# A scatter-add that waits for the scatters of other experts only, with the counts taken from the walk table

### What is the reference?

```python
routing_probs = softmax(x @ gate_w.T)
topk_w, topk_idx = top_k(routing_probs, 4)
topk_w = topk_w / topk_w.sum(axis=-1, keepdims=True)
combine = (one_hot(topk_idx, 16) * topk_w[..., None]).sum(1)
shared = (silu(x @ sg.T) * (x @ su.T)) @ shared_down.T * sigmoid(x @ shared_gate_vec.T)
for e in range(16):
    h = silu(x @ wg[e].T) * (x @ wu[e].T)
    sparse = sparse + (h @ w_down[e].T) * combine[:, e:e+1]
out = residual + shared + sparse
```

### What was edited?

The one semaphore for landed scatters becomes two, one for even and one for odd tiles. Two new rows of the walk table hold, for each tile, how many even and how many odd tiles came before the first tile of its expert (times 16, plus 16 for the padding store). GpSimd reads both values into registers and waits for them in place of the full count. VectorE computes the two rows in slot 29 of the shared expert, and the multiplication by the tokens mask moves from slot 29 to slot 30. `take_row` gets a wait of its own, ScalarE waits on the semaphore of its buffer, and the end of the kernel waits for both semaphores.

```diff
+        def landings(eng, row, n):
+            return eng.snap(eng.value_load(walk[0:1, row, bass.ds(n, 1)], min_val=16, max_val=16 * (SLOT_COLS // 2 + 1)))
...
                 act.wait_ge(scatter_row_ready, n + 1)
-                at_least(act, scattered, n * 16)
+                if not isinstance(n, int) or n > 1:
+                    act.wait_ge(scattered[b], (n // 2 + 1) * 16)
+                    alone(act)
...
             def walk_experts():
+                then(v.tensor_tensor(grid, by_e(cum_e[:, 0, :]), by_s(tile_no[:, :]), ALU.is_le))
+
+            def walk_firsts():
+                then(v.tensor_tensor(grid, grid, by_e(per_e[:, 0, :]), ALU.mult))
+                then(v.tensor_reduce(flag[:, 3, :], grid, AX_X, ALU.add))
+                first, half, rest_of = (tiles_before[:, j, :] for j in range(3))
+                then(v.tensor_copy(first, flag[:, 3, :]))
+                then(v.tensor_scalar(half, first, 1, None, ALU.logical_shift_right))
+                then(v.tensor_tensor(rest_of, first, half, ALU.subtract))
+                then(v.tensor_scalar(walk[:, ODD_AT, :], half, 16.0, 16.0, ALU.mult, ALU.add))
+                then(v.tensor_scalar(walk[:, EVEN_AT, :], rest_of, 16.0, 16.0, ALU.mult, ALU.add))
                 then(v.tensor_tensor(grid, by_e(cum_e[:, 0, :]), by_s(tile_no[:, :]), ALU.is_le))
...
                 if s == 29:
                     walk_experts()
+                    walk_firsts()
+                if s == 30:
                     walk_with_tokens()
-                if s == 30:
                     walk_seq()
...
             def take_row(n, b):
+                if not isinstance(n, int) or n > 1:
+                    pool.wait_ge(scattered[b], (n // 2 + 1) * 16)
+                    alone(pool)
...
             def scatter(n, b):
+                even, odd = landings(pool, EVEN_AT, n), landings(pool, ODD_AT, n)
                 pool.wait_ge(y_ready, n + 1)
                 pool.wait_ge(scatter_row_ready, n + 1)
-                pool.wait_ge(scattered, (n + 1) * 16)
+                alone(pool)
+                pool.wait_ge(scattered[0], even)
+                alone(pool)
+                pool.wait_ge(scattered[1], odd)
                 alone(pool)
...
-                                        compute_op=ALU.add).then_inc(scattered, 16)
+                                        compute_op=ALU.add).then_inc(scattered[b], 16)
...
-            pool.wait_ge(scattered, (tiles + 1) * 16)
+            for b in range(2):
+                pool.wait_ge(scattered[b], (tiles // 2 + 1) * 16)
+                alone(pool)
```

More of the change, by code:

```diff
@@ L93, in build @@
         scatter_row = sb("scatter_row", [P, 2, 2], I32)
-        walk = sb("walk", [P, 5, SLOT_COLS], I32)
-        UNIT_AT, SPLIT_AT, LOAD_AT, NEXT_AT, MORE_AT = range(5)
+        walk = sb("walk", [P, 7, SLOT_COLS], I32)
+        UNIT_AT, SPLIT_AT, LOAD_AT, NEXT_AT, MORE_AT, EVEN_AT, ODD_AT = range(7)
+        tiles_before = sb("tiles_before", [P, 3, SLOT_COLS], I32)
         logits = sb("logits", [P, TILES, LOGITS], F32)
@@ L201, in build @@
         slots_init, slots_out, slots_in = sem("slots_init"), sem("slots_out"), sem("slots_in")
-        scattered = sem("scattered")
+        scattered = [sem("scattered0"), sem("scattered1")]
         consts, idents, passed, si_done = sem("consts"), sem("idents"), sem("passed"), sem("si_done")
@@ L1388, in _ @@
             pool.dma_start(h_dram[TOKENS:TOKENS + P, :], zeros[:, :]).then_inc(pad_out, 16)
-            pool.dma_start(out[TOKENS:TOKENS + P, :], zeros[:, :]).then_inc(scattered, 16)
+            halves = out[TOKENS:TOKENS + P, :].rearrange("(b p) h -> b p h", b=2)
+            for b in range(2):
+                pool.dma_start(halves[b], zeros[b * P // 2:(b + 1) * P // 2, :]).then_inc(scattered[b], 16)
             pool.dma_start(slots_dram.rearrange("(p s) c -> p s c", p=P), slot_tab[:, :, :]).then_inc(slots_init, 16)
```

### What did one profiled run look like?

How to read it: one execution, slowest core, us unless ns; L and a number is a source line. 1 busy time by engine, 2 the same in 40 slices (tenths; PEclk the granted TensorE clock), 3 DMA queues, 4 the chain that set the end, 5 groups by cost and what they waited for, 6 DMA issues and landing times.

```text
span 910.6 us, 19289 instructions
## 1 busy us (share of the span) xinstructions
PE 881.0 (97%) x4648; PEld 774.7 (85%) x4649; DVE 463.1 (51%) x955; ACT 397.2 (44%) x699; POOL 294.6 (32%) x374
## 2 busy tenths in 40 slices
PE   5999989999999999999999999999999999999994
PEld 3788868888888888888999999999999999999993
DVE  7877766447788654434533444435334444344221
ACT  4557464434333344424444454444444544445331
POOL 1000000000004776503444434444444444444442
PEclk9999999999999999999999999999999999999998
DMA  7732333422422273406756766667567666674442
GB/s 267 246 105 92 129 115 131 136 80 94 150 104 89 87 245 107 149 12 199 169 101 153 174 160 147 128 161 175 97 151 180 162 138 137 153 177 80 74 87 36
DMA packets 48356, 122.37 MB, mean 134 GB/s; under 512 B 8064, under 2 KB 8096, under 8 KB 48320
## 3 DMA queue, kind: packets, MB, share of 16 engines
q1 hardware_dynamic: 29440, 82.36, 26.8%
q0 software_dynamic: 18592, 39.04, 24.1%
q10 hardware_dynamic: 288, 0.52, 0.2%
HBM read 93.97 MB, written 27.94 MB: 134 GB/s over the span
## 4 chain that ended last, share of the span: by engine, by line
PE 92%; DVE 4%; DMA 1%; ACT 1%; issue 1%; POOL 0%; SPq 0%; ACTq 0%; POOLq 0%; DVEq 0%
PE ps_gu L1162 18%; PE ps_gu L1164 18%; PE ps_gu L1163 18%; PE ps_sy L1162 10%; PE ps_sy L1163 10%; PE ps_sy L1164 10%; PE ps_gu L1319 3%; PE ps_sy L1301 2%; PE ps_tr L1301 2%; DVE stats L630 1%; DMA acc_first<-in_x 1%; DVE wsh L723 1%; PE ps_tr L1173 1%; DMA out_rows<-y_ring,scatter_row 1%; ACT hn_ring L415 0%
## 5 line engine op out<-in xcount | busy, mean ns | idle before, releaser
L1162 PE MATMUL ps_gu<-weights,ht_hi 128*128 x576 | 198.1, 344 | 0.6 <-DVE act_buf L1105 0.6
L1163 PE MATMUL ps_gu<-weights,ht_hi 128*128 x576 | 186.3, 324 | 0.0
L1164 PE MATMUL ps_gu<-weights,ht_lo 128*128 x576 | 186.3, 323 | 0.0
L1430 POOL DMA_INDIRECT out_rows<-y_ring,scatter_row x72 | 114.3, 1588 | 210.6 <-ACT y_ring L569 147.0
L1099 DVE TENSOR_TENSOR at_lo<-ps_gu,at_hi 128x384 fp32r<-128x384 f32 x72 | 40.1, 557 | 265.1 <-ACT at_hi L557 265.1
L1396 POOL DMA_INDIRECT slot_rows<-payload,slot_i x64 | 69.9, 1092 | 275.5 <-DVE slot_i L902 252.2
L1162 PE MATMUL ps_gu<-sht,wsh 128*128 128x512 f32 (+1 forms) x360 | 139.8, 388 | 1.7 <-DVE sht L731 1.5
L1164 PE MATMUL ps_gu<-sht,wsh 128*128 128x512 f32 (+1 forms) x360 | 139.0, 386 | 0.0
L1163 PE MATMUL ps_gu<-sht,wsh 128*128 128x512 f32 (+1 forms) x360 | 138.9, 386 | 0.0
L569 ACT ACTIVATE y_ring<-ps_sy,scatter_row 128x512 f32<-128x512 f32 x72 | 49.5, 687 | 166.1 <-PE ps_sy L1164 107.7
L1162 PEld LDWEIGHTS ps_gu<-weights,ht_hi 128*128 128x128 f32 x576 | 108.7, 189 | 0.9 <-issue 0.9
(11 more groups left out here) (190 smaller groups left out, 1417.3 us busy)
## 6 DMA issues: line engine op xcount, KB each, us to landing
sh_stage<-in_sh SPq DMA_DIRECT2D x44, 768.0 KB, 4.4
stage<-in_gu SPq DMA_DIRECT2D x64, 352.0 KB, 4.6
stage<-in_dn SPq DMA_DIRECT2D x32, 256.0 KB, 4.5
h_rows<-hn_ring SPq DMA_DIRECT2D x16, 256.0 KB, 6.3
out_rows<-acc_first SPq DMA_DIRECT2D x12, 256.0 KB, 2.1
stage<-in_dn SPq DMA_DIRECT2D x16, 192.0 KB, 4.3
acc_first<-in_x SPq DMA_DIRECT2D x2, 1024.0 KB, 10.1
h_ring<-h_rows,gather_row POOLq DMA_INDIRECT x74, 3.6
```

What stands on the lines that cost most here:

```text
L1162: pe.matmul(dst, lhs_hi, rhs_hi, start=start, stop=False)
L1163: pe.matmul(dst, lhs_hi, rhs_lo, start=False, stop=False)
L1164: return pe.matmul(dst, lhs_lo, rhs_hi, start=False, stop=stop)
L1430: pool.indirect_dma_start(out, bass.IndirectOffsetOnAxis(ap=scatter_row[:, b, 0:1], axis=0), y_ring[:, b, :], None, bounds_check=TOKENS + ...
```

### How fast was the old version?

| what | before |
|---|---|
| median of three runs | 914.5 us |
| the profiled execution, its time | 912.35 us |
| the profiled execution, its span | 910.6 us |
| TensorE busy | 881.0 us (97%) |
| VectorE / ScalarE / GpSimd busy | 463.1 / 397.2 / 294.6 us |
| scatter-adds | 72, 1.59 us busy each on GpSimd |
| issue to landing of a scatter-add | 4.6 / 4.9 / 6.6 us (least, median, most, from 560 us on) |
| first matmul of the shared down product in two slots that follow each other | 289.10 and 297.26 us |

### Faster or slower?

The edit hardly moved the run time (+0.25%).

The change makes the kernel slower: 915.75 us (median of 10 runs, 914.86 to 917.34) against 913.88 us (10 runs, 912.37 to 914.98), a ratio of 1.0025 with a 95% interval of 1.0015 to 1.0035. The profiled execution took 917.34 us, the slowest of its ten, so its span of 915.2 us overstates the loss: it stands 4.6 us above the 910.6 us of before, the medians 1.9 us apart.

A forecast was written before the change was run, and what follows sets the result against it. The prediction took TensorE to bound the kernel. From 914.5 us it took 1.0 us (1.1 us saved at the last scatter, less some 0.1 us) to reach 913.5, and predicted 913.6 us, range 912.9 to 915.2.

The forecast's parts named there:

- the tail: End of the kernel: the last scatter, freed of the landing before it, starts 1.1 us earlier, less some 0.1 us.
- VectorE's slack: Slots 29 and 30 of the shared expert: VectorE's added work leaves about 0.7 us before TensorE stalls; likely no stall.
- The premise: From 560 us on: TensorE bounds the kernel, waits once for 1.6 us behind the last transposes, never for a scatter.
- strongest route to a slower time: Shared part stalls twice for about 1 us as VectorE's slack is overdrawn, and the last tile is padding: 916.8 us.
- padded last tile: End of the kernel: with an odd count of real tiles the last scatter waits as before, 914.6 to 914.8; about a half.
- The second wait at the end: End of the kernel: waiting for a second semaphore gives back some 0.1 us of the 1.1 us saved.
- the last two tiles belong to one expert: Last tiles of the walk: the condition for the forecast saving, given about a half.
- The steady walk: Walk over the expert tiles: GpSimd idles in every step, so scatters that start earlier there shorten nothing.

### Why was the prediction wrong?

**The main cause.** The kernel became slower because the two new rows of the walk table and the helper tile behind them move every SBUF tile behind them by 1632 bytes, and with that TensorE runs the same expert matmuls at a slower pace. Before the change, the stretch from the transposes of the gathered rows through the 12 gate products took 2.35 us in every second tile and 2.42 us in the others; with the change it takes 2.42 us in all. That makes the walk of 72 tiles 2.4 us longer (476.7 to 479.1 us), though TensorE waits for nothing new. The kernel before with nothing but 1632 bytes of unused memory took 916.2 us against 913.26 us, a ratio of 1.0031 (1.0016 to 1.0046). The whole change with 416 more unused bytes, a shift of 2048 bytes, took 912.62 us (ratio 0.9995, 0.9983 to 1.0007) and had the walk back at 476.5 us. The walk's 2.4 us less the 0.8 us that the tail gains make 1.6 us; the medians are 1.9 us apart, with an interval of 1.4 to 3.2 us.

**Where the forecast failed.** It argued that TensorE bounds the walk and never waits for a scatter, and so only the tail and VectorE's slack could move the end. The premise was right: TensorE's only wait late in the kernel is 1.6 us as before. The step that failed is the silent one: where TensorE waits for nothing, its work takes as long as before if its instructions are the same. That left a term of +2.4 us out of the sum, larger than the whole gain at stake. The range ended at 915.2 us, the result was 915.75 us. The forecast's own strongest route to a slower time, stalls behind VectorE and a padded last tile (916.8 us), was another one and did not happen. The forecast also started from 914.5 us, the median of three runs, where ten runs gave 913.88 us. By the differences the miss is larger than by the times: 0.9 us faster was forecast, 1.9 us slower was measured.

**The tail was right in kind.** The forecast was that the last scatter, freed of the landing before it, starts 1.1 us earlier, with 0.1 us given back. From the last scaling to the last scatter it went from 2.97 to 2.13 us, 0.84 us saved. The size was a little off: the scatter started 1.44 us behind its complete result, not 1.1 us. The second wait at the end shows no cost: from the start of the last scatter to the end the profiles have 8.3 us before and 8.2 us after. That the last two tiles belong to one expert, which the saving needs, was luck: the forecast had left it at even chances.

**VectorE's slack was right.** The forecast gave VectorE's new work 5.0 us and left 0.7 us of slack before TensorE would stall. Three more passes over the grid of 1.5 us and five small operations moved the product of slot 30 from 297.56 to 305.83 us in the trace. Of those 8.3 us, 3.2 us are the lateness of the whole kernel there and 5.1 us the new work. Its low part was ready at 307.90 us and TensorE took it up at 308.65 us without a wait, so the slack of 0.7 us was there. The table alone with the old waits took 916.3 us, beside 916.2 us with the unused memory alone.

**The steady walk was right about the scatters.** The forecast held that scatters that start earlier in the walk shorten nothing. Splitting the semaphore and adding the waits, with the full wait kept, took 913.11 us, a ratio of 0.9999, and a walk of 476.5 us. The whole change at a shift of 2048 bytes, where scatters may start earlier, had the same walk of 476.5 us. So neither the added waits nor the earlier scatters matter while TensorE is the bound.

**What the slower profile adds by chance.** The profiled execution is 4.6 us longer in span, more than the 1.9 us between the medians. In it the granted clock was at the lower of its two levels (1.2 GHz) for 3.4 us near 133 us, which made a slot of the shared expert 13.30 us long in place of 11.72 us. TensorE also ran at half its pace for longer before 36 us, which cost 1.4 us. The change at a shift of 2048 bytes had the same 13.3 us slot in its profile and still took 912.23 us there, so that is not the cause of the verdict. The low clock near 133 us came in four profiles: with the change, with the unused 1632 bytes, with the table alone, and with the change at 2048 bytes; the other four did not have it. One profile for each kernel can't say how often it comes. But if only these four kernels had it in every run, it would add 1.6 us to the walk's 2.7 us for the unused bytes alone, and 2.9 us were measured.

**What stays open.** Why these addresses make the pace. A common shift of 1632 bytes loses the fast half, one of 2048 bytes moves it to the other half of the tiles, and moving weights and rows against each other by 1632 or 2464 bytes gives 2.36 us in all tiles. (1632 and 2464 are odd multiples of 32 bytes, 2048 is a multiple of 64. That fits the three patterns; no run tests it.) The addresses are not all of it. In the trace of the change, one early stretch is still fast, 2.34 us, and from the next one on all are slow:

```profile
425.55 0.60 PE L1321 MATMUL ps_sy<-ident,h_ring 128*128 128x128 f32 x4
427.89 0.49 PE L1339 MATMUL ps_gu<-ident,act_buf 128*128 128x128 f32 x3
```

With the semaphore split at the old addresses it is the reverse: the same early stretch is slow, 2.42 us, and every second one behind it is fast:

```profile
422.72 0.60 PE L1303 MATMUL ps_sy<-ident,h_ring 128*128 128x128 f32 x4
425.14 0.49 PE L1321 MATMUL ps_gu<-ident,act_buf 128*128 128x128 f32 x3
```

So how the loop runs may have a part in it too; no run tests that either. The Trainium skill, on its page "SBUF — State Buffer", section "Who interferes with whom", gives TensorE two read ports of its own, one for the moving operand and one for loading weights, and says that it never waits on anyone. The trace agrees that no wait shows; the page says nothing of a pace that depends on addresses, and the pace measured here differs by 5% (0.158 and 0.166 us). No run here tells whether those ports, or the fetching of instructions, are behind it.

### What carries over to other kernels?

When one engine is busy through a long loop, compare the spacing of its own instructions in both traces, block by block, before looking for a wait: 0.07 us in half of 72 tiles (2.6 us) outweighs a saved landing (0.8 us). A new tile of SBUF ahead of others is a change in itself. Two controls tell it from the logic: the old kernel with the same bytes unused, and the new kernel with the shift padded to another size (2048 bytes here). An optimisation in the tail can be judged only once such a side effect is taken out.

### What did the runs show of the hardware?

- TensorE's pace over the same instructions depended on where the tiles behind the walk table lie in SBUF. The walk took 476.5 to 476.7 us at the old addresses, 479.1 to 479.5 us shifted by 1632 bytes, 476.5 us shifted by 2048 bytes, and 475.8 and 477.2 us with rows and weights moved against each other, all at a granted clock of 1.00 there. These are single profiles.
- In four of eight profiles of nearly equal programs the granted clock fell to 1.2 GHz for 3.4 us near 130 us and rose again, at a cost of 1.6 us in one slot; in the other four it stayed at 2.4 GHz. TensorE had been idle for the same 2.37 us shortly before in all eight. Whether one program shows both was not profiled; runs of the kernel before spread over 3 us (912.08 to 915.15).
- A scatter that the profile's chain draws as released by a landing was not held by it. It began in the same instant, GpSimd was past its semaphore waits 1.2 us earlier (905.81 us, then 907.00), and where a landing did release a scatter the start came 0.86 us behind it.
